# Four banks for the first down products, and the statistics of batches 2 and 3 moved into the attention slots

### What does this kernel compute?

```python
x = x + attn_a(layernorm(x))      # the front of this part is what the diff touches
x = x + ffn(layernorm(x))
x = x + attn_b(layernorm(x))
x = x + ffn(layernorm(x))

# attn_a, per batch
q_c  = rms_norm(x @ wq_down.T) * q_norm_w       # 192 columns
kv_c = rms_norm(x @ wkv_down.T) * kv_norm_w     # 64 columns
k_pe = rope(x @ wk_rope.T)                      # 64 columns
q    = [q_c @ wq_up.T, rope(q_c @ wq_rope.T)]
k, v = from kv_c @ wkv_up.T and k_pe
out  = softmax(causal(q k^T) / sqrt(192)) v @ wo.T
```

### What does the change do?

The four down products of batch 0 go to four banks (2, 3, 6, 7) instead of two. The fourth task behind them, which uses bank 6, now stands behind the copies. The statistics of batches 2 and 3 move from between the copies to slots 2 and 3, and their reciprocal root gets its own steps (`late_step`) in slots 3 and 4; the shared refinement in the front covers batch 1 and RMS only, by a new order of columns (`at_col`). x of batches 2 and 3 is loaded last, and the second half of the query weights directly behind the rope weights.

```diff
--- before.py
+++ after.py
@@ -81,6 +81,11 @@
 def token_count(b, k):
 
     return 1 + 14 * b + k - 4 * (b - (k == 0)) if b else 1 + k
+
+
+def at_col(p):
+
+    return (0, 3, 1, 2)[p] * TB
 
 
 def free_after(e, sem, count):
@@ -252,6 +257,7 @@
             sem(n) for n in ("ln_stats", "ln_aggr", "ln_ref", "ln_norm"))
         at_bn, at_agg, at_ref = sem("at_bn"), sem("at_agg"), sem("at_ref")
         at_root = sem("at_root")
+        late_ref = sem("late_ref")
         wo_b_in = sem("wo_b_in")
         xt_mm, xt_hi_s, xt_lo_s = sem("xt_mm"), sem("xt_hi_s"), sem("xt_lo_s")
 
@@ -566,8 +572,6 @@
             for k in range(RSQRT - 3, RSQRT):
                 rsqrt_step(k, at_ref, 2 - (RSQRT - 3), at_v[:, tiles], at_r[:, tiles], at_t[:, tiles])
 
-        REST_TILES = (BATCH - 1) * TB
-
         def rest_stats(k):
 
             e = nc.vector
@@ -582,22 +586,31 @@
             for k in range(k0, k1):
                 e.bn_aggr(at_mv[:, TB + k, :], at_stats[:, TB + k, :]).then_inc(at_agg, 1)
 
-        def rest_variance():
-            e, tiles = nc.vector, slice(TB, BATCH * TB)
-            e.wait_ge(at_agg, BATCH * TB)
-            e.tensor_scalar(at_v[:, tiles], at_mv[:, tiles, 1], LN_EPS, None, ALU.add).then_inc(rms_ref, 1)
+        def second_variance():
+            e, to, of = nc.vector, slice(at_col(1), at_col(1) + TB), slice(TB, 2 * TB)
+            e.wait_ge(at_agg, 2 * TB)
+            e.tensor_scalar(at_v[:, to], at_mv[:, of, 1], LN_EPS, None, ALU.add).then_inc(rms_ref, 1)
+
+        def late_step(k):
+
+            e, to, of = nc.vector, slice(at_col(2), at_col(3) + TB), slice(2 * TB, BATCH * TB)
+            if k == 0:
+                e.wait_ge(at_agg, BATCH * TB)
+                e.tensor_scalar(at_v[:, to], at_mv[:, of, 1], LN_EPS, None, ALU.add).then_inc(late_ref, 1)
+            else:
+                rsqrt_step(k - 1, late_ref, 1, at_v[:, to], at_r[:, to], at_t[:, to])
 
         def at_norm(p, t, e=nc.vector):
             free_after(e, xt_mm, 2 * p)
             if t == 0:
                 if p == 0:
                     e.wait_ge(at_ref, 5)
+                elif p == 1:
+                    e.wait_ge(rms_ref, RSQRT + 2)
                 else:
-                    e.wait_ge(rms_ref, RSQRT + 2)
-
-            def rows(m):
-                return m[:, bass.ds(p * TB + t, 1)]
-            e.tensor_scalar(xn[:, t, :], rows(x).rearrange("p a d -> p (a d)"), rows(at_mv)[:, :, 0], rows(at_r),
+                    e.wait_ge(late_ref, RSQRT + 1)
+            r, c = p * TB + t, at_col(p) + t
+            e.tensor_scalar(xn[:, t, :], x[:, r, :], at_mv[:, r, 0:1], at_r[:, c:c + 1],
                             ALU.subtract, ALU.mult).then_inc(ln_norm, 1)
 
         def ln_step(k, p, xb):
@@ -664,7 +677,7 @@
 
         def down_bank(b, t):
 
-            return bank[1 if b else 2 + t % 2]
+            return bank[1 if b else (2, 3, 6, 7)[t]]
 
         def split_mm(o, pairs, start, stop):
             n = len(pairs)
@@ -742,14 +755,14 @@
                 for two in range(2):
                     rows = slice(64 * hh + 32 * two, 64 * hh + 32 * two + 32)
                     sp_.dma_start(wqr[rows, :, 0:QR], qrr[hh, two]).then_inc(wqr_in, 16)
-            for b in range(2, BATCH):
-                sp_.dma_start(x[:, b * TB:(b + 1) * TB, :], xr[b]).then_inc(x_in_s[b], 16)
+            sp_.dma_start(wqu[:, 8:16, 0:QR], qu[:, 8:16, :]).then_inc(wqu_in[1], 16)
             sp_.dma_start(cos2[:, :, :], c_cos).then_inc(tables_in, 16)
             sp_.dma_start(sin2[:, :, :], c_sin).then_inc(tables_in, 16)
             sp_.dma_start(mask[:, :], c_mask).then_inc(tables_in, 16)
-            sp_.dma_start(wqu[:, 8:16, 0:QR], qu[:, 8:16, :]).then_inc(wqu_in[1], 16)
             sp_.dma_start(wo_nat[:, :, :], wo.rearrange("(c p) d -> p c d", p=P)).then_inc(wo_in, 16)
             sp_.dma_start(wv2[:, :, 0, :], kvu[1]).then_inc(wv_in, 16)
+            for b in range(2, BATCH):
+                sp_.dma_start(x[:, b * TB:(b + 1) * TB, :], xr[b]).then_inc(x_in_s[b], 16)
 
             for k in range(2):
                 hs = slice(HEADS // 2 * k, HEADS // 2 * (k + 1))
@@ -1156,7 +1169,7 @@
                     dve.wait_ge(sq, (b + 1) * 2 * TB)
                     nc.vector.tensor_scalar(rms_v[:, :], ms[:, :], RMS_EPS, None, ALU.add).then_inc(rms_ref, 1)
                 elif n < 0:
-                    cols = slice(AT_COLS if b else TB, AT_COLS + 2 * TB)
+                    cols = slice(AT_COLS if b else at_col(1), AT_COLS + 2 * TB)
                     rsqrt_step(k - 1, rms_ref, c0, both_v[:, cols], both_r[:, cols], both_t[:, cols])
                 elif n < TB:
                     dve.wait_ge(rms_ref, c0 + RSQRT)
@@ -1281,6 +1294,9 @@
                     dve_xt(1)
                 if s in (2, 3):
                     dve_tasks(dve, *early_tasks(s + 1))
+                    for k in range(TB):
+                        rest_stats((s - 1) * TB + k)
+                    rest_aggregate((s - 1) * TB, s * TB)
 
             def dve_slot(s, b, nb):
                 def do(step, n, *k):
@@ -1290,6 +1306,8 @@
 
                 def between(k):
 
+                    if b == 0 and (s == 3 and k >= 4 or s == 4 and k < 3):
+                        late_step(k - 4 if s == 3 else 9 + k)
                     if m == BATCH:
                         if 4 <= u <= 13 and k in NORM_AT:
                             if u == 4 and k == NORM_AT[0]:
@@ -1358,12 +1376,7 @@
             dve_tasks(dve, N0, N0 + 1)
             for t in range(TB):
                 first_copy(t)
-                for k in range(TB + 3 * t, min(TB + 3 * t + 3, REST_TILES)):
-                    rest_stats(k)
-                if t == 1:
-                    rest_aggregate(TB, TB + 4)
-            rest_aggregate(TB + 4, REST_TILES)
-            rest_variance()
+            second_variance()
             dve.wait_ge(dp_cp, TB)
             for k in range(1 + RSQRT + TB):
                 token_step(k, 0)
@@ -1715,11 +1728,10 @@
             pe.wait_ge(prep_act, N0)
             pe.wait_ge(prep_dve, N0)
             for t in range(TB):
-                if t >= 2:
-                    pe.wait_ge(dp_cp, t - 1)
                 down(0, t)
-            pe_tasks(pe, N0 + 1, N1 + 1)
+            pe_tasks(pe, N0 + 1, N1)
             pe.wait_ge(dp_cp, TB)
+            pe_tasks(pe, N1, N1 + 1)
             pe.wait_ge(tok, 1 + TB)
             to_features(0, 0)
             to_features(0, 1)
```

### What did one profiled run look like?

One profiled execution on the slowest core, in us unless ns is written; L12 is line 12 of the kernel. 1 busy time (PEld: TensorE's weight loads), 2 busy tenths in 40 slices (PEclk: granted clock), 3 DMA queues, 4 the chain that ended last, 5 costly groups with the idle time before them and its releaser, 6 DMA issues.

```text
span 804.6 us, 15155 instructions
## 1 busy us (share of the span) xinstructions
PE 752.3 (94%) x4556; PEld 648.2 (81%) x4556; DVE 661.9 (82%) x2168; ACT 587.4 (73%) x1451; POOL 467.6 (58%) x392
## 2 busy tenths in 40 slices
PE   4889989999999999999998999999999999999998
PEld 3878878878888888878887888877888788887887
DVE  4778999988999998899998999887676878777643
ACT  4258999987999987989887899985437576674232
POOL 0579999999999999999999999940000000000000
PEclk9599999999999999999999999999999999999999
DMA  9821101000000000100000210000000000000000
GB/s 228 257 73 39 24 13 22 14 14 21 21 21 14 21 15 17 24 21 14 19 17 15 65 23 14 21 14 14 1 2 1 0 1 1 2 15 13 27 27 27
DMA packets 20656, 23.97 MB, mean 30 GB/s; under 512 B 6848, under 2 KB 15488, under 8 KB 20192
## 3 DMA queue, kind: packets, MB, share of 16 engines
q1 hardware_dynamic: 19072, 20.85, 10.4%
q0 software_dynamic: 624, 2.12, 0.9%
q10 hardware_dynamic: 880, 0.04, 0.1%
HBM read 11.46 MB, written 2.10 MB: 17 GB/s over the span
## 4 chain that ended last, share of the span: by engine, by line
PE 60%; issue 12%; DVE 12%; ACT 9%; DVEq 0%; ACTq 0%
PE bank L672 12%; PE bank L674 11%; PE bank L673 11%; PE bank L1629 7%; ACT prob L910 5%; PE bank L1646 2%; PE bank L1643 2%; PE bank L1657 2%; PE bank L1659 2%; DVE pt_lo L1251 2%; DVE o_b L1257 2%; ACT prob L890 1%; ACT pt_hi L919 1%; DVE bias_m L1200 1%; PE bank L1592 1%
## 5 line engine op out<-in xcount | busy, mean ns | idle before, releaser
L823 POOL TENSOR_SCALAR hot<-raw_gu,lut 128x352 f32<-128x352 int32 x120 | 178.7, 1489 | 12.2
L829 POOL TENSOR_TENSOR total<-total,hot 128x352 f32<-128x352 f32 (+1 forms) x168 | 159.3, 948 | 14.0
L890 ACT ACTIVATE prob<-bank,bias_m 128x128 f32<-128x128 f32 (+3 forms) x256 | 135.6, 530 | 31.6 <-DVE bias_m L1200 30.6
L1200 DVE CUSTOM_DVE_ANT_0 bank<-bank,mask 128x128 f32<-128x128 f32 (+3 forms) x256 | 125.6, 494 | 20.8 <-issue 19.6
L910 ACT ACTIVATE prob<-prob,rden 128x128 f32<-128x128 f32 (+3 forms) x240 | 122.2, 553 | 6.5 <-DVE rden L1234 5.0
L1251 DVE TENSOR_TENSOR pt_lo<-bank,pt_hi 128x512 fp32r<-128x512 f32 x160 | 109.1, 682 | 12.7 <-ACT pt_hi L919 12.2
L1629 PE MATMUL bank<-ident,prob 128*128 128x128 f32 x640 | 98.8, 277 | 13.2 <-ACT prob L910 9.7
L919 ACT CAST pt_hi<-bank 128x512 fp32r<-128x512 f32 x160 | 94.3, 589 | 13.5 <-PE bank L1629 9.4
L1629 PEld LDWEIGHTS bank<-ident,prob 128*128 128x128 f32 x640 | 72.8, 140 | 30.5 <-ACT prob L910 23.3
L823 POOL TENSOR_SCALAR hot<-raw_dn,lut 128x352 f32<-128x352 int32 (+1 forms) x60 | 87.1, 1451 | 6.1
L672 PE MATMUL bank<-kt_hi,qt_hi 128*128 128x128 f32 (+3 forms) x256 | 86.7, 339 | 1.2 <-ACT prob L890 0.8
(11 more groups left out here) (213 smaller groups left out, 2044.9 us busy)
## 6 DMA issues: line engine op xcount, KB each, us to landing
o_b<-o_a SPq DMA_DIRECT2D x64, 128.0 KB, 2.2
x<-in_L_attn_a_x_dram SPq DMA_DIRECT2D x4, 512.0 KB, 7.7
wo_nat<-in_L_attn_a_wo_dram SPq DMA_DIRECT2D x1, 2048.0 KB, 14.2
out_dram<-x SPq DMA_DIRECT2D x16, 128.0 KB, 1.8
wqu<-in_L_attn_a_wq_up_dram SPq DMA_DIRECT2D x2, 768.0 KB, 8.3
wo_b<-wo_a SPq DMA_DIRECT2D x2, 512.0 KB, 4.3
wqr<-in_L_attn_a_wq_rope_dram SPq DMA_DIRECT2D x4, 192.0 KB, 7.1
raw_dn<-in_L_ffn_down_idx_dram POOLq DMA_DIRECT2D x1, 688.0 KB, 6.6
```

Of the source, the lines that this page charges most:

```text
L823: nc.gpsimd.tensor_scalar((hot if v else total)[:, 0:n], raw[:, c:c + n], float(v), lut[:, v:v + 1], ALU.is_equal, ALU.mult).then_inc(lut_ ...
L829: nc.gpsimd.tensor_tensor(dst, total[:, 0:n], hot[:, 0:n], ALU.add).then_inc(lut_sum, 1)
L890: nc.scalar.activation(prob[:, n % 2, h, 0:w], bank[2 + h % 2][:, 0:w], ACT.Exp, bias=bias_m[:, n % 2, h:h + 1], scale=-1.0, accum_out=den ...
L1200: nc.vector.tensor_tensor_reduce(out=bank[2 + h % 2][:, 0:w], in0=bank[2 + h % 2][:, 0:w], in1=mask[:, TB * P - w:TB * P], scale=1.0, scal ...
```

### How fast was the old version?

| what | value |
|---|---|
| time, median of 3 runs | 805.18 us (801.78 to 805.82) |
| profiled execution, its span | 804.6 us |
| TensorE busy | 752.3 us (94%) |
| VectorE busy | 661.9 us (82%) |
| ScalarE busy | 587.4 us (73%) |
| GpSimd busy | 467.6 us (58%) |

### Faster or slower?

Change in run time: +1.0%.

The changed kernel takes 813.15 us (median of 4 runs, 807.75 to 814.73) against 804.38 us of the kernel before (median of 4 runs, one more than stood in the table above). The ratio is 1.0103, 95% interval 1.0063 to 1.0143: slower by 1.0%, where 799.0 us had been forecast. The profiled execution took 811.67 us, with a span of 809.8 us. TensorE is busy 752.6 us in it, against 752.3: what was added is waiting.

The account below looks back on a forecast made before the run. TensorE, busy nearly all the time behind the first 70 us, was taken to bound the kernel, so front gains reach the end in full: 805.2 - 7.2 - 3 + 4 = 799.0 us, range 794 to 804 us.

Parts of the forecast that it names:

- 10.2 us were to be gained in the front: Front of the kernel: 7.2 us from an earlier RMS chain and 3 us from a clock staying at full level.
- "about 4 us" given back in the slots: Slots 2 to 4: all of the 2.9 us of statistics and near half of the late chain paid on the path.
- 7.2 us for the earlier RMS chain: Front: RMS chain starts about 5.0 us earlier, so token transposes could start near 24.1 in place of 31.34.
- 3 us for a full clock afterwards: Work from 34.73 us on: shortens by 3 us if TensorE's clock stays at full level, waits for ScalarE and VectorE allowed for.
- With four banks the products run through: Front, down products of batch 0: the third and fourth no longer wait for VectorE's copies; part of the 7.2 us.
- the way to a slower result: Gaps before the first query product lower the clock; VectorE's work in slots 2 to 4 paid in full: 809 us; slower 0.06.

### Why was the prediction wrong?

**The main cause.** The prediction was 799.0 us, faster; measured was 813.15 us, slower by 1.0%. The change moved the statistics of batches 2 and 3 from the front of the kernel into the attention slots 2 and 3, and their reciprocal root into twelve small steps in slots 3 and 4. The statistics are the main cause: with them alone left out, the changed kernel falls from 1.0103 of the time before to 0.9994 (0.9974 to 1.0014), by 8.8 us. With the late steps alone left out it falls to 1.0057 (1.0038 to 1.0076), by 3.7 us. Without both it is at 0.9963 (0.9949 to 0.9978), so the two cost 11.3 us together. The ratio of the full change is itself known only to 0.4%, 3 us; measured against the kernel without both, the statistics cost 7.6 us and the late steps 2.5. In the traces, from the first score product of slot 2 to the first addition of the attention's result to x, the time grows by 7.9 us with the statistics alone (49.0 to 56.9) and by 2.3 us with the late steps alone (49.0 to 51.3).

Two terms of the sum were wrong, by about the same amount: 4 us were to be given back in the slots, and it was 11.3; 10.2 us were to be gained in the front, and it was 3.0. With only one of the two misses the kernel would have come out near the time before (an estimate from these figures: 804.4 - 10.2 + 11.3 = 805.5, or 804.4 - 3.0 + 4 = 805.4 us).

**The step that made the kernel slower: "about 4 us" given back in the slots.** The statistics had been priced at their busy time, 2.9 us, and the late chain at half of its own. Three terms were missing or too small:

- The aggregates of the statistics. A block takes 1.7 us up to the next instruction of VectorE (54.28 to 56.01 in slot 2) and 1.8 in slot 3, so the two take 3.6 us.
- The late steps lie on the path more fully than by half, and are longer in slot 3 than in the front. TensorE's gap ahead of slot 3's first query product (the product that makes the slot's queries) is 4.09 us with them and 1.96 us without.
- TensorE's clock. The traces show the half clock right behind the gaps. After the gap of 2.58 us in slot 2 the first product takes 0.76 us in place of 0.48, and the five of them reach the next product in 2.26 us (57.19 to 59.45) in place of 1.24 (58.72 to 59.96). In slot 3 it is 2.17 against 1.21, and the half clock lasts beyond them: from this query product to that of slot 4 the changed kernel takes 6.50 us in place of 5.23. So slot 2 pays 1.0 us more and slot 3 1.3. The prediction put a price on the clock in the front alone, as a gain.

The Trainium skill, "TensorE: Matmul & The Clock Gate", Part 1, says that the throttled state is the default and that activity releases it. By that rule a gap costs more than its own length, and these rows agree.

The changed kernel enters slot 2 with a lead of 3.3 us (first score product at 48.02 in place of 51.28) and ends 5.2 us behind (spans of 809.8 and 804.6). The measured ledger for these 8.5 us: 1.7 and 3.9 us of longer gaps and 2.3 us behind them, mostly clock, 7.9 in all. That this work would be paid "on the path" was right in kind; the size was 11.3 us by the times, not 4.

**Was it the place inside the slot?** No, not alone. With the same two blocks moved behind the rotation of the queries, one slot earlier, the kernel took 811.46 us (1.0093, 1.0072 to 1.0114). The gap in slot 2 fell from 2.58 to 0.85 us, and one gap of 1.86 us came behind each block; that of slot 3, now behind the late steps alone, was 1.37 us. In these slots VectorE is in the loop between TensorE's own products at every step (row maximum, rotation, low part), and what delays it by 1.7 us delays TensorE wherever of the two tried places it stands. Other places, such as one tile of statistics at a time, were not tried.

**Was it GpSimd?** No gain was found. With its lookup held back until the late steps were done, these took 0.15 to 0.17 us in place of up to 0.91 us, and TensorE's gap in slot 3 fell from 4.09 to 3.06 us. But the kernel took 811.85 us (1.0094), 0.0009 less than with it, which the intervals do not separate. Its trace shows why the shorter gap paid nothing: the half clock behind it lasted longer, and the next query product, that of slot 4, came 7.31 us behind it in place of 6.50, at a granted clock of 0.64 in place of 0.74. Over slots 2 to 4, up to the first addition to x, it took 58.2 us against 57.8. Why the clock came back later stays open.

**The front: 10.2 us forecast, 3.0 us measured.** The forecast was 7.2 us for the earlier RMS chain and 3 us for a full clock afterwards. With the late work left out and all of the rest of the change kept, the kernel gained 3.0 us (0.9963). Two steps failed:

- "With four banks the products run through" took the down products to be at full clock. In one profiled execution of the changed front they were (the one without the late statistics), and the transposes of the tokens started at 24.76 us: 6.6 us ahead of 31.34, close to the forecast 24.1. In the full change they started at 28.82, only 2.5 us ahead, and with all late work left out at 26.74, 4.6 us ahead. In the profiled executions of the changed kernel and of five variants, the one with the four banks alone among them, the task ahead of them took 3.67 or 3.68 us in place of 2.00, and the down products shared the low clock. The durations tell how: TensorE's first eight transposes take 1.94 us in every trace, against 1.09 for eight at full clock, so the clock starts low. In the trace before it had risen when that task began at 13.36 us; with the late work left out the down products reach their full-clock duration after 19.2 us, in the full change after 22.7. Then the RMS chain starts at 23.07 us (late work left out) or 25.14 us (full change), in place of 20.73; in the full change the task also began 1.0 us later, behind a wait of 0.50 us for its weights. Since the four banks alone change nothing ahead of that task, this is likely a variation between executions that the single profile of before did not show; how often the kernel before meets it stays open, and so does whether the new order of loads has a part.
- The 3 us of clock. The clock did come back earlier than before, but it still fell: the changed front leaves TensorE idle for 2.29 us ahead of the first query product, where before it was 1.48 us, and the half clock follows. With the late work left out the granted clock is 0.50 from 30 to 40 us and 1.00 from 40 to 50; before, it was still 0.51 from 40 to 44. The prediction had named this fall, together with VectorE's work in the slots paid in full, as the way to a slower result, with too little weight and at 809 us, 4 us short.

The four banks by themselves gave nothing that the runs resolve: in the kernel before they gave 803.1 us (0.9989, 0.9966 to 1.0011), so at most 2.7 us. The RMS chain then still started at 24.63 us, with VectorE's statistics between the copies. How the front's 3.0 us are shared between the banks, the statistics taken out and the loads was not separated: the intervals of 0.9989 and 0.9963 overlap.

### What carries over to other kernels?

Work moved out of a waiting engine's way in a short prologue is not free in a pipelined stage, even if the engine shows idle time there. Look whether the engine stands in the loop of the engine that bounds the stage: each block then can cost its whole length up to the next instruction waited for, as it did here at both tried places, and the low clock behind the gap on top. And take the clock of a short early stage from more than one profiled execution before a gain is worked out from it.

### What did the runs show of the hardware?

- Small VectorE instructions can be held by GpSimd's, but not by every one. A step on 128x8 elements with two inputs from SBUF took 0.17 us with GpSimd idle and 0.77 us beside GpSimd's addition: it started at 68.14 and ended at 68.91, and the addition ran from 67.96 to 68.89. The eleven steps of the front, where GpSimd is idle, take 0.17 us each. The Trainium skill, "SBUF — State Buffer", section "Who interferes with whom", says that a VectorE instruction with two SBUF inputs contends with a GpSimd instruction that reads SBUF, and that the shared ports are an exclusive lock. For GpSimd's additions the trace agrees, with these two ends 0.02 us apart. It does not hold for all of GpSimd's reads: in the kernel without the late statistics the same step took 0.17 us at 59.99, wholly within a comparison of GpSimd's lookup (TENSOR_SCALAR on 128x352, 58.97 to 60.43), and 0.16 us at 61.77 within the next (61.56 to 63.19). All its eleven refining steps took 0.15 to 0.17 us, with the lookup running.
- The half clock followed idle times of 1.28 us (slot 3 without the late statistics: 0.76 us for the first product) and 2.58 us, but not always. In the kernel without the late chain the query products of slot 2 behind a gap of 2.58 us began at full clock, 0.47 us for the first, and fell to 0.62 us only with the third. So behind gaps of one length the half clock sets in at different products.
- In the window from 14 to 22 us of the changed kernel the row gives a granted clock of 1.00, while the down products in it take 0.47 us, the duration of the half clock in the trace before. So at the very start of these traces the durations are the surer sign.
